# Loading in sixteen pieces, with the first layer norm made inside the loading stage

### What does this kernel compute?

```python
def _layernorm(x, axis=-1, eps=1e-05):
    m = jnp.mean(x, axis=axis, keepdims=True)
    v = jnp.var(x, axis=axis, keepdims=True)
    return (x - m) / jnp.sqrt(v + eps)

def _L0_xattn_ref(x, context, Wg, bg, W1, b1, W2, b2):
    logits = jnp.einsum('bsd,de->bse', context, Wg) + bg
    scores_topk, idx_topk = jax.lax.top_k(logits, K)
    weights = jax.nn.softmax(scores_topk, axis=-1)
    ...
    h = jax.nn.relu(jnp.einsum('bsd,edf->bsef', x, W1) + b1)
    y = jnp.einsum('bsef,efd->bsed', h, W2) + b2
    out = jnp.einsum('bsed,bse->bsd', y, combine)
```

### Which lines change?

The context gets a buffer for all eight chunks, so that no transfer has to wait for a buffer. SP issues x and context in turn, eight pieces of each, without waits, each with a semaphore of its own, and no longer waits for x at the end. VectorE's loop takes the statistics of a chunk of x in front of the split of the context chunk, and after it the reciprocal root and the shift of the chunk before. ScalarE, which had no work in this phase, takes the square roots (with eps as its bias, so GpSimd now sets eps first) and writes the normalised rows as scale times x plus shift. n0 is gone. Loops with registers become unrolled ones.

```diff
@@ -140,38 +140,36 @@
 
     nc = k.nc
     with ExitStack() as here:
-        stage = k.sb("ctx_stage", [128, 2, CH], F32, here)
+        stage = k.sb("ctx_stage", [128, CHUNKS, CH], F32, here)
         wr = k.sb("router_w", [D, 8], F32, here)
         br = k.sb("router_b", [128, 8], F32, here)
+        bst = k.sb("first_bst", [128, TILES, 6], F32, here)
+        agg = k.sb("first_agg", [128, TILES, 2], F32, here)
+        std, rstd, shift = (k.sb(f"first_{w}", [128, TILES], F32, here) for w in ("std", "rstd", "shift"))
         ps = [k.ps(f"ps_logit{u}", here) for u in range(2)]
-        loaded = k.counter("loaded", 4, 16)
-        arrived = [k.counter(f"arrived{u}", PAIRS, 16) for u in range(2)]
-        high = k.counter("high", CHUNKS)
-        low = k.counter("low", CHUNKS)
-        scored = k.counter("scored", CHUNKS)
-        kept = k.counter("kept", CHUNKS)
+        loaded = k.counter("loaded", 2, 16, slots=0)
+        arrived = [k.counter(f"arrived{c}", 1, 16, slots=0) for c in range(CHUNKS)]
+        x_in = [k.counter(f"tokens_in{c}", 1, 16, slots=0) for c in range(CHUNKS)]
+        high = k.counter("high", CHUNKS, slots=0)
+        scored = k.counter("scored", CHUNKS, slots=0)
+        kept = k.counter("kept", CHUNKS, slots=0)
+        stats = k.counter("stats", CHUNKS, slots=0)
+        merged = k.counter("merged", CHUNKS, slots=0)
+        rooted = k.counter("rooted", CHUNKS, slots=0)
+        inverted = k.counter("inverted", CHUNKS, slots=0)
+        placed = k.counter("shifted", CHUNKS, slots=0)
+        eps_ready = k.counter("eps_ready", 1, slots=0)
         made = k.chain("constants")
-        cleared = k.counter("cleared", 1)
+        cleared = k.counter("cleared", 1, slots=0)
         block = here.enter_context(nc.Block())
 
         @block.sync
         def _(sp):
-            sp.nop().then_inc(loaded.sem, loaded.credit)
-            for a in arrived:
-                sp.nop().then_inc(a.sem, a.credit)
             sp.dma_start(wr[:], router_w).then_inc(loaded.sem, 16)
             sp.dma_start(br[:], router_b.partition_broadcast(128)).then_inc(loaded.sem, 16)
-            with sp.Fori(0, PAIRS) as it:
-                for u in range(2):
-                    c = it * 2 + u
-
-                    sp.wait_ge(low.sem, low.free(c))
-                    sp.sem_inc(k.passed, 1)
-                    sp.wait_ge(scored.sem, scored.free(c))
-                    sp.sem_inc(k.passed, 1)
-                    sp.dma_start(stage[:, u], ctxT[:, cols(c)]).then_inc(arrived[u].sem, 16)
-            sp.dma_start(k.X[:, :N // 2], x[:, :N // 2]).then_inc(loaded.sem, 16)
-            sp.dma_start(k.X[:, N // 2:], x[:, N // 2:]).then_inc(loaded.sem, 16)
+            for c in range(CHUNKS):
+                sp.dma_start(k.X[:, cols(c)], x[:, cols(c)]).then_inc(x_in[c].sem, 16)
+                sp.dma_start(stage[:, c], ctxT[:, cols(c)]).then_inc(arrived[c].sem, 16)
             for by_column, by_row in turned_bias:
                 sp.dma_start(by_row.rearrange("(e d) -> e d", d=D), by_column.rearrange("d e -> e d"),
                              allow_slow_non_contiguous=True).then_inc(k.b2_turned.sem, 16)
@@ -184,54 +182,80 @@
                 sp.dma_start(k.last_rows[part * LAST_BLANK:(part + 1) * LAST_BLANK]
                              .rearrange("(p r) d -> p (r d)", p=128), zeros[:, :LAST_BLANK // 128 * D]) \
                     .then_inc(k.last_blank.sem, 16)
-            sp.wait_ge(loaded.sem, loaded.done(3))
 
         @block.gpsimd
         def _(pool):
-            pool.nop().then_inc(cleared.sem, cleared.credit)
+            pool.memset(k.eps[:], EPS).then_inc(eps_ready.sem, 1)
             pool.memset(k.xn[:].rearrange("p s n -> p (s n)")[:, :BLANK // 128 * DW].bitcast(F32), 0.0) \
                 .then_inc(cleared.sem, 1)
             made(pool, pool.memset(k.rows[:, :, D:], 0.0))
             made(pool, pool.iota(k.slot[:], [[D, TPC]], base=0, channel_multiplier=1,
                                  allow_small_or_imprecise_dtypes=True))
-            made(pool, pool.memset(k.eps[:], EPS))
             made(pool, pool.memset(k.ident[:], 0.0))
             made(pool, pool.affine_select(out=k.ident[:], in_=k.ident[:], compare_op=ALU.not_equal, fill=1.0,
                                           base=0, pattern=[[-1, D]], channel_multiplier=1))
 
+        @block.scalar
+        def _(act):
+            nc.scalar.preload_act_table_set("sqrt_and_others")
+            act.wait_ge(eps_ready.sem, eps_ready.done(0))
+            for c in range(CHUNKS + 1):
+                if c < CHUNKS:
+                    part = cols(c, TPC)
+                    act.wait_ge(merged.sem, merged.done(c))
+                    act.activation(std[:, part], agg[:, part, 1], ACT.Sqrt, bias=k.eps[:]).then_inc(rooted.sem, 1)
+                if c >= 1:
+                    act.wait_ge(placed.sem, placed.done(c - 1))
+                    for i in range((c - 1) * TPC, c * TPC):
+                        act.activation(k.rows[:, i, :D], k.X[:, cols(i, D)], ACT.Identity, bias=shift[:, i:i + 1],
+                                       scale=rstd[:, i:i + 1])
+
         @block.vector
         def _(dve):
-            for s in (high, low, kept):
-                dve.nop().then_inc(s.sem, s.credit)
+            def place(c):
+                part = cols(c, TPC)
+                dve.wait_ge(rooted.sem, rooted.done(c))
+                dve.reciprocal(rstd[:, part], std[:, part]).then_inc(inverted.sem, 1)
+                dve.wait_ge(inverted.sem, inverted.done(c))
+                dve.scalar_tensor_tensor(shift[:, part], agg[:, part, 0], -1.0, rstd[:, part], ALU.mult, ALU.mult) \
+                    .then_inc(placed.sem, 1)
+
             dve.wait_ge(loaded.sem, loaded.done(1))
-            with dve.Fori(0, PAIRS) as it:
-                for u in range(2):
-                    c = it * 2 + u
-                    dve.wait_ge(arrived[u].sem, arrived[u].done(it))
-                    hi, lo = (k.context[:, cols(c, TPC), part, :] for part in range(2))
-                    tok = stage[:, u].rearrange("p (t q) -> p t q", q=D)
-                    dve.tensor_copy(hi, tok).then_inc(high.sem, 1)
-                    dve.wait_ge(high.sem, high.done(c))
-                    dve.tensor_tensor(lo, tok, hi.bitcast(F32), ALU.subtract).then_inc(low.sem, 1)
-                    dve.wait_ge(scored.sem, scored.done(c))
-                    dve.tensor_tensor(
-                        logits[:, cols(c, TPC * 8)].rearrange("p (t e) -> p t e", e=8),
-                        ps[u][:, :TPC * 8].rearrange("p (t e) -> p t e", e=8),
-                        br[:].unsqueeze(1).to_broadcast([128, TPC, 8]), ALU.add).then_inc(kept.sem, 1)
+            for c in range(CHUNKS):
+                dve.wait_ge(x_in[c].sem, x_in[c].done(0))
+                for i in range(c * TPC, c * TPC + TPC):
+                    done = dve.bn_stats(bst[:, i], k.X[:, cols(i, D)])
+                done.then_inc(stats.sem, 1)
+                dve.wait_ge(arrived[c].sem, arrived[c].done(0))
+                hi, lo = (k.context[:, cols(c, TPC), part, :] for part in range(2))
+                tok = stage[:, c].rearrange("p (t q) -> p t q", q=D)
+                dve.tensor_copy(hi, tok).then_inc(high.sem, 1)
+                dve.wait_ge(stats.sem, stats.done(c))
+                for i in range(c * TPC, c * TPC + TPC):
+                    done = dve.bn_aggr(agg[:, i], bst[:, i])
+                done.then_inc(merged.sem, 1)
+                dve.wait_ge(high.sem, high.done(c))
+                dve.tensor_tensor(lo, tok, hi.bitcast(F32), ALU.subtract)
+                dve.wait_ge(scored.sem, scored.done(c))
+                dve.tensor_tensor(
+                    logits[:, cols(c, TPC * 8)].rearrange("p (t e) -> p t e", e=8),
+                    ps[c % 2][:, :TPC * 8].rearrange("p (t e) -> p t e", e=8),
+                    br[:].unsqueeze(1).to_broadcast([128, TPC, 8]), ALU.add).then_inc(kept.sem, 1)
+                if c >= 1:
+                    place(c - 1)
+            place(CHUNKS - 1)
 
         @block.tensor
         def _(pe):
-            pe.nop().then_inc(scored.sem, scored.credit)
             pe.wait_ge(loaded.sem, loaded.done(1))
-            with pe.Fori(0, PAIRS) as it:
-                for u in range(2):
-                    c = it * 2 + u
-                    pe.wait_ge(arrived[u].sem, arrived[u].done(it))
-                    pe.wait_ge(kept.sem, kept.free(c))
-                    for t in range(TPC):
-                        last = pe.matmul(ps[u][:, 8 * t:8 * t + 8], stage[:, u, D * t:D * t + D], wr[:],
-                                         start=True, stop=True, skip_group_check=True)
-                    last.then_inc(scored.sem, 1)
+            for c in range(CHUNKS):
+                pe.wait_ge(arrived[c].sem, arrived[c].done(0))
+                if c >= 2:
+                    pe.wait_ge(kept.sem, kept.done(c - 2))
+                for t in range(TPC):
```

(5 more changed lines are left out.)

### What did one profiled run look like?

One profiled execution on the slowest core, in us unless ns is written; L12 is line 12 of the kernel. 1 busy time (PEld: TensorE's weight loads), 2 busy tenths in 40 slices (PEclk: granted clock), 3 DMA queues, 4 the chain that ended last, 5 costly groups with the idle time before them and its releaser, 6 DMA issues. The chain is left out here.

```text
span 2039.6 us, 35954 instructions
## 1 busy us (share of the span) xinstructions
PE 1485.5 (73%) x10648; PEld 1251.6 (61%) x10648; DVE 1088.5 (53%) x3267; ACT 920.3 (45%) x1926; POOL 965.1 (47%) x1331
## 2 busy tenths in 40 slices
PE   3007991489998148888600796499999999899987
PEld 2007991477998137777600696377777666688865
DVE  4402225745222747777540222478877887465677
ACT  0003440266332138788300343367777665556643
POOL 1374551376455051121037455558554476475756
PEclk9999996599999569999655898599999998799999
DMA  7925873031674223322021332544334435266722
GB/s 149 396 70 152 234 218 93 2 116 59 179 217 149 82 83 91 94 85 70 1 82 55 86 97 65 152 130 128 107 103 104 109 107 202 81 198 182 198 78 74
DMA packets 210672, 248.54 MB, mean 122 GB/s; under 512 B 35968, under 2 KB 168448, under 8 KB 208832
## 3 DMA queue, kind: packets, MB, share of 16 engines
q1 hardware_dynamic: 189120, 201.78, 34.6%
q0 software_dynamic: 21376, 44.61, 6.7%
HBM read 150.15 MB, written 96.13 MB: 121 GB/s over the span
## 5 line engine op out<-in xcount | busy, mean ns | idle before, releaser
L936 POOL DMA_INDIRECT out_rows<-m_yr,ids x220 | 211.3, 960 | 237.3 <-DVE ids L1120 192.1
L1063 ACT ACTIVATE m_hf<-m_psu,m_b 128x256 f32<-128x256 f32 x284 | 116.7, 470 | 356.1 <-PE m_psu L1005 356.0
L548 POOL DMA_INDIRECT in_rows<-Y,sent_to x192 | 199.2, 1037 | 143.1 <-issue 57.6
L1018 PEld LDWEIGHTS m_psy<-m_raw,m_hf 128*128 128x128 f32 x1760 | 213.4, 192 | 5.5
L1005 PE MATMUL m_psu<-m_xt,m_raw 128*128 128x256 f32 x880 | 212.8, 386 | 2.2 <-DVE m_xt L1109 1.2
L1018 PE MATMUL m_psy<-m_raw,m_hf 128*128 128x128 f32 x1760 | 213.8, 275 | 0.0
L3223 DVE TENSOR_REDUCE a_mx<-a_pss 128x4 f32<-128x512 f32 x256 | 173.4, 680 | 49.0 <-PE a_pss L2960 43.0
L992 PE MATMUL m_pst<-ident,select 128*128 128x128 f32 x220 | 43.7, 282 | 194.5 <-DMA select<-in_rows 192.6
L3136 ACT ACTIVATE Y<-a_psx 128x512 f32<-128x512 f32 x256 | 151.1, 598 | 53.2 <-PE a_psx L2977 46.5
L1005 PEld LDWEIGHTS m_psu<-m_xt,m_raw 128*128 128x128 f32 x880 | 161.7, 194 | 21.0 <-issue 3.1
L2977 PEld LDWEIGHTS a_psx<-a_stat,a_ring 128*128 128x128 f32 x1024 | 159.7, 208 | 18.9 <-issue 6.7
(11 more groups left out here) (399 smaller groups left out, 3407.5 us busy)
## 6 DMA issues: line engine op xcount, KB each, us to landing
m_raw<-in_L0f_w SPq DMA_DIRECT2D x41, 512.0 KB, 3.6
m_raw<-in_L0x_w SPq DMA_DIRECT2D x39, 512.0 KB
select<-in_rows SPq DMA_DIRECT2D x110, 136.0 KB
last_rows<-xn SPq DMA_DIRECT2D x6, 2048.0 KB, 47.5
a_ring<-mov_long SPq DMA_DIRECT2D x384, 32.0 KB
a_stat<-stat_long SPq DMA_DIRECT2D x48, 256.0 KB, 4.3
m_xr<-last_rows SPq DMA_DIRECT2D x96, 128.0 KB
out_rows<-m_yr SPq DMA_DIRECT2D x96, 128.0 KB
```

What stands on the lines that cost most here:

```text
L548: pool.indirect_dma_start(k.in_rows[:], bass.IndirectOffsetOnAxis(ap=k.sent_to[:, j, i:i + 1], axis=0), rows[:, i], None).then_inc(sem, 16)
L936: pool.indirect_dma_start(k.out_rows[:], bass.IndirectOffsetOnAxis(ap=k.ids[:, n:n + 1], axis=0), yr[:, b % OUT, i], None).then_inc(y_out[ ...
L1018: last = pe.matmul(psy[b % 2][:, D * i:D * i + D], hf[:, b % 2, f * B + D * i:f * B + D * i + D], raw[:, v, UP + f * D:UP + f * D + D], st ...
L1063: last = act.activation(hf[:, b % 2, part], psu[b % 2][:, part], func, bias=b1[:, v, f:f + 1])
```

### What were the times without the change?

| | us |
|---|---|
| three runs | 2038.22, 2058.62, 2052.76 (median 2052.76) |
| profiled execution, its own time | 2041.34 |
| its span, first to last instruction | 2039.6 |
| end of setup, by SP | 36.65 |
| end of r0, by VectorE | 58.05 |
| end of n0, by VectorE | 78.06 |
| first scatter of m0 on GpSimd | 79.10 |

### Did it help?

Change in run time: -1.1%.

| | before | after |
|---|---|---|
| median of the runs compared, us | 2053.10 (2038.22 to 2058.62, 4 runs) | 2027.87 (2024.16 to 2031.14, 4 runs) |
| profiled execution, us | 2041.34 | 2031.14 |
| its span, us | 2039.6 | 2029.3 |
| first scatter of m0, us from the span's start | 79.10 | 51.47 |

The ratio is 0.9887, with a 95% interval of 0.9839 to 0.9935: the changed kernel is faster, by 1.1%. Executions that ran over 1.5% longer than the fastest of their kernel, three in all and all of them in the experiments, are left out of medians and ratios. The forecast was 2021 us in a range of 2009 to 2038, with faster by over 1% as the likeliest.

The account below looks back on a forecast made before the run. The opening was taken as bound by m0's first scatter, gated by the phases and the zeroing; moving it from 79.1 to 53.0 us saves 26.1 us off 2047, giving 2021 us, range 2009 to 2038.

Parts of the forecast that it names:

- What counts is the first scatter: Opening: no TensorE work of m0 starts before the last of 64 chained scatters lands, so the first one's start counts.
- SP and the pieces: Setup loading: sixteen issues end about 8.3 us, last piece lands at 16.5, SP done at 24.9, in_rows zeroed at 51.0.
- VectorE: Setup loop: 2.83 us a chunk by busy time over count, 2.43 for the first, from 5.1 to 27.3 us.
- ScalarE: End of setup: eight Identities of 0.41 us after VectorE's loop, 3.3 us, so ScalarE ends setup at 30.6.
- the later sets it: First scatter at the later of phases (30.6 + 21.40 + 1.04 = 53.0 us) and zeroing (51.0): 53.0, not 79.1.
- the sign that I had named for "wrong": Before m0: a first scatter that waits for the blanks would show the prediction wrong.
- The sum: Whole kernel: first scatter and m0 start 26.1 us earlier, all behind in series; 26.1 off 2047 gives 2021 us.
- Pieces or zeroing late: Opening: at 203 GB/s or with longer bias writes, the scatter waits for blanks until 59.0; about 2027 us; chance 0.13.
- VectorE slow: VectorE and ScalarE in setup: at full durations setup ends at 35.9, scatter at 58.4, about 2026 us; chance 0.10.
- Pieces one after another: Setup loading: pieces in series at 2.8 us, last in at 46.7, zeroing at 81.2; about 2049 us, no change; chance 0.05.
- The gain not passed on: After the opening: some later stage waits for something tied to the start; costs 26.1 us, about 2047 us; chance 0.06.
- The clock: TensorE later: half clock takes twice as long; 26 us of it eat the gain, 52 end at 2073 us; chance 0.04.

Follow-up runs that it names:

- the second set: The changed kernel profiled and timed again with no edit, beside the kernel before: median 2021.70 us, ratio 0.9868.
- the delayed run: Changed kernel with 15 idle GpSimd memsets between the wait for the blanks and m0's first scatter: median 2050.23 us, ratio 1.0003 to the kernel before.
- the norm alone: Changed kernel with the norm kept in the loading stage but only two context buffers, so SP waits again: median 2033.84 us, ratio 0.9949 to the kernel before.
- the tables in r0: Changed kernel with bias tables and last_rows blanks issued in r0, last chunk normalised on VectorE, route phases waiting for one constant: 2013.82 us, ratio 0.9834 to before.
- the run with the blanks first: Changed kernel with the three blanks of in_rows issued ahead of the two turned bias tables: one execution, 2031.51 us, no ratio.

### Why was the prediction right, step by step?

**What counts is the first scatter.** Right, and shown: delaying it alone takes the whole gain away. m0's first work came 27.6 us earlier, for a shift of 27.6.

**SP and the pieces.** Right in size. Sixteen issues without a wait end at 10.3 (8.3 predicted; they follow one another every 0.47 us and not 0.4, and five of the later ones took 0.55 to 0.73 us each), the last piece is in at 16.3 (16.5), SP is through at 25.75 (24.9), the blanks have landed at 51.2 (51.0). The assumption behind the last two, that the bias writes keep their old length behind the pieces, held to about 1 us. The runs that moved the tables show how much hung on it.

**VectorE.** This term was mis-sized: 2.83 us a chunk from busy time over count, 2.35 measured from start to start. The loop ended at 24.85 and not 27.3. The lower bound of the prediction, 2.43, had the shifts hidden; the trace shows that nearly every operation overlaps a little with the next. TensorE, which by the prediction would not hold VectorE up, did so in the first two chunks, for 0.54 and 0.21 us.

**ScalarE.** Right: eight Identities at the end, 3.18 us (3.3 predicted), no table load between. They start at 24.61, behind the last shift but one and 0.24 us before VectorE is done. With the shorter loop they ended setup at 27.79 instead of 30.6.

**What sets the scatter.** Here the step "the later sets it" was right as a rule and named the wrong one. With r0 at 21.36 (21.40 predicted) and 1.04 behind it, the phases were done at about 50.2, and the zeroing, at 51.2, became the later of the two. The prediction had the two 2 us apart in the other order. Since its term for the phases was 2.8 us too long and its term for the zeroing nearly exact, the scatter came 1.5 us earlier than the forecast's 53.0, and the sign that I had named for "wrong", a scatter that waits for the blanks, turned up without a loss. That the scatter is 1.5 us off and not 2.8 is luck: the two terms happened to lie within 3 us of each other.

**The sum.** 26.1 us were predicted. The first scatter moved by 27.6 and 26.4 in two traces; the medians moved by 25.2 us (2053.10 - 2027.87) and 23.0 (2044.71 - 2021.70), and the ratio of the second set is 27 us of 2046. The forecast stood at 2047 between two base times 11.4 us apart; the median of before in the comparison is 2053.10, and 26.1 off that is 2027.0. That choice, and hardly a term of the sum, is what separates 2021 from 2027.87; the larger sets of before, at 2044 to 2045, lie nearer to 2047.

**The rivals.** Pieces or zeroing late: the limit came true, its lateness did not. VectorE slow: the opposite. Pieces one after another: excluded by 16.3 us, and by 14.9 for four. The gain not passed on: excluded. The clock: a longer stay at a lower clock was there in the profiled execution (18.1 us of the streaming phase), and such phases lasted 439.7 to 463.6 us, at mean clocks of 0.94 to 0.87. In the five traces with a scatter before 62 us they took 453.5 to 463.6; with a later one 439.7 to 447.2 in four and 460.1 to 461.5 in three, the delayed run among these. So a late start doesn't bring the short phase by itself, but all the short ones have a late start, and one trace per kernel can't say whether that is chance. What the clock takes back over many runs is small beside the gain: the ratios follow the shift to within 0.0022 (4.5 us), apart from the norm alone. The price that the prediction set on it was also too high: a product of this phase took 0.168 us at 0.50 (20.00 us for 119) and 0.097 at 1.00 (19.67 for 203), 1.7 times as long and not twice.

### What carries over to other kernels?

Where phases are joined by barriers, the price of a step is that of whatever ends last at the next barrier, the issuing engine's own program included: after taking away the longest, list all that now end within a few microseconds, since the next limit is one of them. Transfers of tiny elements did least harm here in a block that wanted no large load and lasted nearly as long as their issue (the tables in r0). A loop on VectorE is better sized by the distance from start to start of like instructions (2.35 us here) than by its durations (2.83).

### What did the runs show of the hardware that was not expected?

- Two tables of 4 KB, copied element by element, kept the DMA engines 67% to 78% busy at 1 to 6 GB/s for 8 us at a stretch (33 to 41 us of the run with the blanks first, where 1666 of 1667 packets were under 512 B), and on another queue stretched the landing of 256 KB pieces from at most 6.5 us to 19.4 to 25.9.
- The issue of a transfer can itself block the engine: that of the second table took 4.35 us behind sixteen pieces, 9.43 behind four of 1 MB, and 21.52 behind pieces and blanks, but 1.78 where the pieces had been spread out by waits for buffers. On ScalarE, at the very start, it took 1.00.
- One and the same phase of TensorE's work took between 439.7 us at a mean granted clock of 0.94 and 463.6 at 0.87. That is 1.2% of the span, as much as this change is worth.
